# Attention of unit u-2 ahead of the scores of unit u, and both score masks ahead of the maxima

## The chip, the cores and the metric

The kernel runs on one core of one Trainium2 chip. The metric is the time of one execution on the device in microseconds (us); lower is better. The engines are TensorE (PE, whose weight loads have a row of their own, PEld), VectorE (DVE), ScalarE (ACT), GpSimd (POOL) and SyncE (SP), which here only issues DMAs. Each engine runs its own list of instructions in order and waits for others by semaphores.

## What is computed

Two layers of chunked cross-attention, each followed by a residual and a normalisation over time. Batch 16, 256 channels, 2048 time steps, 8 heads of 32, chunks of 64 time steps that attend only within themselves. All tensors are fp32.

```python
qh, kh, vh = proj(ctx, Wq, bq), proj(ctx, Wk, bk), proj(ctx, Wv, bv)   # per layer
scores = jnp.einsum('bnqhd,bnkhd->bnhqk', qh, kh) * scale
scores = scores + jnp.where(km[:, :, None, None, :] > 0, 0.0, NEG)
attn = jax.nn.softmax(scores, axis=-1)
out = jnp.einsum('bnhqk,bnkhd->bnqhd', attn, vh).reshape(N, T, C)
out = (out @ W_out.T + b_out).transpose(0, 2, 1) * masks + x
x = (out - mean_over_time(out)) * rsqrt(var_over_time(out) + EPS)
```

Queries, keys and values of both layers come from the same context, so that the attention of layer 1 doesn't depend on the result of layer 0; only the residual does.

## The kernel before

The time axis is cut into blocks of 512 steps: 4 blocks in each of 16 batches, 64 blocks. A block in one layer is a unit; unit u = 2i + l is block i in layer l, 128 units in all. Even units are layer 0, odd units layer 1.

Each engine's order is written out by hand, and units are software-pipelined. On PE `pe_block` (L378) does for each unit u, in this order: the scores of u (`score`, L321); the attention of u-2 (`attend`, L357); the first halves of the k and q projections of u+1 (`fill_qk`); the two transposes of the softmax of u-1 (`transposes`, L340); the second halves of k and q; the value projection of u+1 (`fill_v`); the output projection of u-2 (`fill_out`). PE's main loop goes over i = 2 to 62 (L415), two units a pass; blocks 0 and 1 and the end are written out. Projections split each fp32 operand in a high and a low part and make three passes.

The scores of a unit fill four banks of PSUM (`scores`). DVE adds the key mask out of PSUM into SBUF in two halves (`mask_scores`, L571) and takes each row's maximum (`maxima`, L582). POOL subtracts the maximum (`shift`), ACT takes the exponential (`exponentials`, L456), DVE sums and inverts (`sums`, `invert`), POOL multiplies (`divide`). PE then transposes the result into the same four banks of PSUM, which must have been read by both masks of unit u by then; ACT copies it to `softT` (`store_softT`, L450), which the attention reads. The attention writes the two banks `att`, which hold the value projection of unit u until ACT has copied it (`store_v`, L442). ACT and DVE take the attention's result as `o_hi` (L460) and `o_lo` (L560) for the output projection, and DVE takes that one out (`take_out`, L594).

The waits of the two functions that change places are these; and those of `transposes`, which writes over the scores, stand with them.

```python
# score(u), L322 to L328
pe.wait_ge(q_stored, 2 * u + 2)
pe.wait_ge(k_stored, 2 * u + 2)
reached(pe, masked, 2 * u)
reached(pe, softT_stored, 2 * u - 2)
# attend(u), called for u - 2, L360 to L365
pe.wait_ge(v_stored, 2 * u + 6)
pe.wait_ge(v_moved, 64 * (u + 1))
pe.wait_ge(softT_stored, 2 * u + 2)
# transposes(u, l, hf), called for u - 1, L341 and L344
pe.wait_ge(divided, 2 * u + hf + 1)
pe.wait_ge(masked, 2 * u + 4)
```

ACT's order for a unit (`act_block`, L478) is: `o_hi` of u-2, k half 0 of u+1, a normalisation, q half 0, exponential half 0 of u, `softT` half 0 of u-1, exponential half 1, k and q half 1, v half 0, in even units the split of the next block's context (`split_ctx_hi`, L422), `softT` half 1, v half 1. DVE's order (`dve_block`, L634) is: mask and maximum of half 0, mask and maximum of half 1, `o_lo`, sum and inverse of each half with statistics between them in odd units, the next key mask, take-out.

Of the kernel before, what the change touches and what calls it, by code (L numbers as in the profile page):

```python
# [33 lines left out]
HALVES = 2  # L34
# [5 lines left out]
UNITS = BLOCKS * LAYERS  # L40
# [9 lines left out]
def build_attention(nc, x, ctx_in, mask, w_in_t, b_in, w_out_t, b_out, out):  # L50
# [9 lines left out]
    with ExitStack() as es:  # L60
# [106 lines left out]
        def exists(index, count):  # L167
            return not isinstance(index, int) or 0 <= index < count
# [98 lines left out]
        def _(pe):  # L267
# [33 lines left out]
            def fill_v(u, l, half):  # L301

                if exists(u - 3, UNITS):
                    pe.wait_ge(o_lo_stored, 2 * u - 5 + half)
                project_values(l, half)
# [51 lines left out]
            def attend(u, l):  # L357

                if exists(u + 2, UNITS):
                    pe.wait_ge(v_stored, 2 * u + 6)  # L360
                else:
                    pe.wait_ge(o_lo_stored, 2 * u)
                pe.wait_ge(v_moved, 64 * (u + 1))
                pe.wait_ge(softT_stored, 2 * u + 2)
                pe.sem_inc(pe_waited)  # L365
                for p in range(PAIRS):
                    for c in range(2):
                        col = (2 * p + c) * CHUNK
                        for g in range(KT):
                            keys = slice(g * CHUNK, (g + 1) * CHUNK)  # L370
                            for rt in range(ROW_TILES):
                                d = slice(rt * HEAD_DIM, (rt + 1) * HEAD_DIM)
                                mm = nc.tensor.matmul(att[g][d, col:col + CHUNK], v_sb[l][keys, p, c, d],  # L373
                                                      softT[keys, p // HALF_PAIRS, c, p % HALF_PAIRS, rt, :],
                                                      start=True, stop=True)
                mm.then_inc(att_filled, 1)

            def pe_block(i):  # L378
                for l in range(LAYERS):
                    u = 2 * i + l  # L380
                    if exists(u, UNITS):
                        score(u)
                    if exists(u - 2, UNITS):
                        attend(u - 2, l)
                    if exists(u + 1, UNITS):
                        if l == 1:

                            pe.wait_ge(ctx_lo_ready, i + 2)
                        for bank in range(2):
                            fill_qk(u + 1, 1 - l, 0, bank)  # L390
                    if exists(u - 1, UNITS):
                        for hf in range(HALVES):
                            transposes(u - 1, 1 - l, hf)
                    if exists(u + 1, UNITS):
                        for bank in range(2):
                            fill_qk(u + 1, 1 - l, 1, bank)
                        for half in range(HALVES):
                            fill_v(u + 1, 1 - l, half)
                    if exists(u - 2, UNITS):
                        for m in range(KT):  # L400
                            fill_out(u - 2, l, m)
# [150 lines left out]
        def _(dve):  # L552
# [29 lines left out]
            def maxima(u, l, hf):  # L582
                dve.wait_ge(masked, 2 * u + hf + 1)
                nc.vector.reduce_max(top[:, l, hf, :], per_softmax(soft[l][:, hf]), AX.X).then_inc(topped, 1)  # L584
# [49 lines left out]
            def dve_block(i, b=None, norm0=False):  # L634
                r = i - 1
                before = b is not None
                for l in range(LAYERS):
                    u = 2 * i + l
                    for hf in range(HALVES):
                        mask_scores(u, l, hf)  # L640
                        maxima(u, l, hf)
                    if exists(u - 2, UNITS):
                        store_o_lo(u - 2, l)
                    sums(u, l, 0)
                    invert(u, l, 0)
                    if l == 1 and before:
                        dve.wait_ge(x_added, r + 1)
                        statistics(0, r, b)
                    sums(u, l, 1)
                    invert(u, l, 1)  # L650
                    if l == 1 and norm0:
                        dve.wait_ge(res1_added, r - ATT_RING + 1)
                        statistics(1, r - ATT_RING, b)
                    if l == 1 and exists(i + 1, BLOCKS):
                        make_key_neg(i + 1)
                    if before:
                        if l == 1 and norm0:

                            dve.wait_ge(res1_added, r - ATT_RING + 1)
                        elif l == 0 and exists(r - 1, BLOCKS):  # L660

                            dve.wait_ge(x_added, r)
                        take_out(l, r)
                if exists(i + 1, BLOCKS):
                    dve.wait_ge(key_neg_ready, i + 2)
# [182 lines left out]
```

## Time and profile before

| | |
|---|---|
| median of 3 runs | 2095.23 us (2094.86 to 2097.79) |
| profiled execution | 2094.93 us, span 2093.1 us |
| mean granted TensorE clock | 0.989 |
| busy: PE, PEld, DVE, POOL, ACT | 97%, 82%, 76%, 69%, 64% |
| DMA queues' share of 16 engines | 36.4% |
| chain that ended last | PE 95%, DVE 2%, issue 1% |

The span goes from the first to the last instruction. A row of a timeline has the start in us, the length in us, the engine, the line, the operation and its operands, and how many instructions of a kind were merged in it; brackets hold the engine's idle time ahead of it and what ended it ("issue" is time in which the engine waited for nothing that the profile shows). An engine's name with a q is its sequencer, which handles waits, registers and branches.

### The profile page before, as it was taken

Reading aid. Unit: us, or ns where it says so; the run is one execution under the profiler, and the core shown is the slowest. Engines: PE = TensorE matmul, PEld = TensorE weight load, DVE = VectorE, ACT = ScalarE, POOL = GpSimd, SP = SyncE. Lnnn points to the kernel's source line nnn. Section 1 sums busy time; section 2 is a strip of 40 time slices with the busy share of each in tenths; the row PEclk is TensorE's granted clock in tenths of the full one; section 3 lists DMA queues with packets and bytes.
Section 4 is the critical chain, followed back from the end, with each engine's and each line's share of the span. In section 5 each row is a group of like instructions: output and inputs, shape, how many; then the busy total and the mean of one; then the engine's idle time right before and its main releaser. Section 6 shows DMA issues by size and latency. Waiting matters only on the chain.

```text
span 2093.1 us, 104151 instructions
## 1 busy us (share of the span) xinstructions
PE 2025.5 (97%) x44544; PEld 1715.3 (82%) x44544; DVE 1600.6 (76%) x2002; ACT 1335.6 (64%) x1849; POOL 1445.6 (69%) x744
## 2 busy tenths in 40 slices
PE   6989999999999999999999999999999999999993
PEld 5778888888888888888888888888888888888882
DVE  4666877877877877877877877878778778778777
ACT  4555666666666676676676666666666666666654
POOL 4556676676776776676676776777777776776764
PEclk9999999999999999999999999999999999999997
DMA  4232333443432443443343443343333333333323
GB/s 114 65 94 69 101 93 87 114 113 85 114 114 85 111 116 86 108 119 87 105 117 91 105 114 94 105 112 96 105 107 102 103 102 108 103 99 111 103 78 122
DMA packets 246430, 212.31 MB, mean 101 GB/s; under 512 B 48768, under 2 KB 180352, under 8 KB 246400
## 3 DMA queue, kind: packets, MB, share of 16 engines
q1 hardware_dynamic: 246400, 211.88, 36.4%
q8 instruction: 22, 0.36, 0.1%
q14 instruction: 8, 0.07, 0.0%
HBM read 111.16 MB, written 33.55 MB: 69 GB/s over the span
## 4 chain that ended last, share of the span: by engine, by line
PE 95%; DVE 2%; issue 1%; ACT 0%; POOL 0%; DMA 0%; ACTq 0%; DVEq 0%; SPq 0%; POOLq 0%
PE proj L270 53%; PE scores L336 9%; PE att L270 9%; PE att_ps L270 9%; PE scores L352 7%; PE att L373 5%; PE att_ps L373 4%; DVE res L607 0%; DVE stats L614 0%; DMA res<-w_in_t_dram 0%; DVE soft L576 0%; DVE total L588 0%; ACT res L472 0%; DVE o_lo L563 0%; DVE att L599 0%
## 5 line engine op out<-in xcount | busy, mean ns | idle before, releaser
L738 POOL TENSOR_TENSOR soft<-soft,top 128x1024 f32<-128x1024 f32 x256 | 487.8, 1905 | 398.6 <-DVE top L584 398.6
L744 POOL TENSOR_TENSOR soft<-soft,inv_total 128x1024 f32<-128x1024 f32 x256 | 483.5, 1909 | 103.1 <-DVE inv_total L592 103.1
L465 ACT ACTIVATE o_hi<-att,bias_in 128x512 fp32r<-128x512 f32 x128 | 88.1, 688 | 554.9 <-PE att_ps L373 554.9
L576 DVE TENSOR_TENSOR soft<-scores,key_neg 128x1024 f32<-128x1024 f32 x256 | 312.3, 1220 | 110.8 <-PE scores L336 101.9
L588 DVE TENSOR_REDUCE total<-soft 128x16 f32<-128x1024 f32 x256 | 311.2, 1216 | 88.5 <-ACT soft L458 88.5
L270 PE MATMUL proj<-ctx_hi,w_in_lo 128*128 128x512 f32 x1024 | 350.8, 424 | 18.2 <-DVE w_in_lo L670 10.8
L270 PE MATMUL proj<-ctx_hi,w_in_hi 128*128 128x512 f32 x1024 | 323.4, 397 | 0.0
L270 PE MATMUL proj<-ctx_lo,w_in_hi 128*128 128x512 f32 x1024 | 322.8, 396 | 0.0
L584 DVE TENSOR_REDUCE top<-soft 128x16 f32<-128x1024 f32 x256 | 312.4, 1220 | 8.8
L458 ACT ACTIVATE soft<-soft 128x1024 f32<-128x1024 f32 x256 | 269.9, 1054 | 2.3 <-POOL soft L738 2.2
L599 DVE SCALAR_TENSOR_TENSOR masked_out<-proj,bias_out,mask 128x512 f32<-128x512 f32 x128 | 96.1, 751 | 219.2 <-PE proj L270 219.2
L454 ACT ACTIVATE softT<-scores 128x1024 f32<-128x1024 f32 x256 | 259.6, 1015 | 0.3 <-PE scores L352 0.3
L270 PEld LDWEIGHTS proj<-ctx_lo,w_in_hi 128*128 128x128 f32 x1024 | 194.1, 190 | 46.0
L270 PEld LDWEIGHTS proj<-ctx_hi,w_in_hi 128*128 128x128 f32 x1024 | 194.1, 190 | 45.5
L270 PEld LDWEIGHTS proj<-ctx_hi,w_in_lo 128*128 128x128 f32 x1024 | 174.9, 190 | 61.9 <-DVE w_in_lo L670 10.8
L336 PEld LDWEIGHTS scores<-k,q 32*64 32x64 f32 x16384 | 186.5, 130 | 47.0 <-issue 46.9
L432 ACT ACTIVATE k<-proj,bias_in 128x512 f32<-128x512 f32 x256 | 175.5, 686 | 51.7 <-PE proj L270 51.7
L336 PE MATMUL scores<-k,q 32*64 32x64 f32 x16384 | 204.1, 232 | 1.1 <-ACT q L439 0.7
L472 ACT ACTIVATE res<-res,neg_mean_rstd,rstd (+1 forms) x244 | 183.7, 804 | 18.1 <-POOL neg_mean_rstd L773 18.1
L373 PE MATMUL att_ps<-softT,v 64*32 64x64 f32 x8192 | 186.2, 225 | 7.1 <-issue 7.1
L373 PE MATMUL att<-softT,v 64*32 64x64 f32 x8192 | 181.6, 225 | 8.0 <-issue 2.9
L439 ACT ACTIVATE q<-proj,bias_q 128x512 f32<-128x512 f32 x256 | 174.5, 681 | 14.4 <-PE proj L270 13.9
(55 smaller groups left out, 3889.9 us busy)
## 6 DMA issues: line engine op xcount, KB each, us to landing
v<-v_new SPq DMA_DIRECT2D x512, 128.0 KB, 2.5
ctx_raw<-ctx_dram SPq DMA_DIRECT2D x64, 512.0 KB, 6.0
mask<-mask_dram SPq DMA_DIRECT2D x128, 256.0 KB, 3.5
x_raw<-x_dram SPq DMA_DIRECT2D x64, 512.0 KB, 5.1
out_dram<-res SPq DMA_DIRECT2D x64, 512.0 KB, 2.7
key_mask<-mask_dram SPq DMA_DIRECT2D x128, 64.0 KB, 2.7
res<-w_in_t_dram SPq DMA_DIRECT2D x2, 768.0 KB, 6.0
res<-w_out_t_dram SPq DMA_DIRECT2D x2, 256.0 KB, 4.8
```

Source lines behind the costliest of these rows:

```text
L270: mm = nc.tensor.matmul(dst, w, m, start=(j == 0), stop=(j == len(products) - 1))
L336: mm = nc.tensor.matmul(scores[c * CHUNK:(c + 1) * CHUNK, rt, col:col + CHUNK], q_sb[rows, g, tok], k_sb[rows, g, tok], start=True, stop=True)
L373: mm = nc.tensor.matmul(att[g][d, col:col + CHUNK], v_sb[l][keys, p, c, d], softT[keys, p // HALF_PAIRS, c, p % HALF_PAIRS, rt, :], start= ...
L432: nc.scalar.activation(k_sb[:, m, :], proj[0][:, :], ACT.Identity, bias=bias_in[:, l, KT + m:KT + m + 1]).then_inc(k_stored, 1)
L454: nc.scalar.activation(softT[:, hf], probsT[:, hf], ACT.Copy).then_inc(softT_stored, 1)
L458: nc.scalar.activation(soft[l][:, hf], soft[l][:, hf], ACT.Exp).then_inc(exp_done, 1)
L472: a = nc.scalar.activation(res[:, i % RES_RING, m, :], res[:, i % RES_RING, m, :], ACT.Identity, bias=neg_mean_rstd[:, l, m:m + 1], scale= ...
L576: nc.vector.tensor_tensor(soft[l][:, hf].rearrange("p r c g k -> p r (c g k)"), scores[:, :, hf * cols:(hf + 1) * cols], key_neg[:, hf].re ...
L584: nc.vector.reduce_max(top[:, l, hf, :], per_softmax(soft[l][:, hf]), AX.X).then_inc(topped, 1)
L588: nc.vector.reduce_sum(total[:, l, hf, :], per_softmax(soft[l][:, hf]), AX.X).then_inc(totalled, 1)
L738: nc.gpsimd.tensor_tensor(per_softmax(soft[l][:, hf]), per_softmax(soft[l][:, hf]), top[:, l, hf, :].unsqueeze(2).to_broadcast([P, SOFTMAX ...
L744: nc.gpsimd.tensor_tensor(per_softmax(soft[l][:, hf]), per_softmax(soft[l][:, hf]), inv_total[:, l, hf, :].unsqueeze(2).to_broadcast([P, S ...
```

## The change

In `pe_block` the attention of unit u-2 goes ahead of the scores of unit u. In `dve_block` both masks of a unit go ahead of both maxima. Nothing else changes: no instruction is added or removed, and all waits stay with their functions.

```diff
@@ -378,10 +378,10 @@
             def pe_block(i):
                 for l in range(LAYERS):
                     u = 2 * i + l
+                    if exists(u - 2, UNITS):
+                        attend(u - 2, l)
                     if exists(u, UNITS):
                         score(u)
-                    if exists(u - 2, UNITS):
-                        attend(u - 2, l)
                     if exists(u + 1, UNITS):
                         if l == 1:
 
@@ -638,6 +638,7 @@
                     u = 2 * i + l
                     for hf in range(HALVES):
                         mask_scores(u, l, hf)
+                    for hf in range(HALVES):
                         maxima(u, l, hf)
                     if exists(u - 2, UNITS):
                         store_o_lo(u - 2, l)
```

## Rows read from the trace of the kernel before

**Rows 1.** The page's first part: engine, busy us, share of the span, instructions.

```profile
PE 2025.5 (97%) x44544; PEld 1715.3 (82%) x44544; DVE 1600.6 (76%) x2002; ACT 1335.6 (64%) x1849; POOL 1445.6 (69%) x744
```

**Rows 2.** Waits, 300 to 1980 us: who waited for what, total us, times, longest.

```profile
PEld att L373 <- issue: 9.7, 53, 0.2
```

**Rows 3.** Timeline of PE's weight loads, an even unit and the next odd one.

```profile
1010.52 1.46 PEld L336 LDWEIGHTS scores<-k,q 32*64 32x64 f32 x128 [0.36 <-issue]
1012.16 0.14 PEld L373 LDWEIGHTS att<-softT,v 64*32 64x32 f32 x3 [0.18 <-issue]
...
1013.60 0.30 PEld L270 LDWEIGHTS proj<-ctx_hi,w_in_lo 128*128 128x128 f32 x2
...
1016.59 1.08 PEld L352 LDWEIGHTS scores<-ident,soft 64*128 64x128 f32 x32 [0.37 <-issue]
...
1026.34 1.46 PEld L336 LDWEIGHTS scores<-k,q 32*64 32x64 f32 x128 [0.36 <-issue]
1027.88 0.10 PEld L373 LDWEIGHTS att<-softT,v 64*32 64x32 f32 x1
...
1029.31 0.30 PEld L270 LDWEIGHTS proj<-ctx_hi,w_in_lo 128*128 128x128 f32 x2
...
1042.05 0.17 PEld L336 LDWEIGHTS scores<-k,q 32*64 32x64 f32 x8 [0.36 <-issue]
```

**Rows 4.** PE's sequencer by line in the same units: length ns, first and last start us.

```profile
L360 PEldq FUSED_REGOPS  x1: 46/46/46, 1011.8 to 1011.8; - x1
...
L365 PEldq EVENT_SEMAPHORE  x1: 51/51/51, 1012.1 to 1012.1; - x1
...
L322 PEldq ALU_OP  x1: 32/32/32, 1022.8 to 1022.8; - x1
...
L328 PEldq EVENT_SEMAPHORE  x1: 51/51/51, 1025.7 to 1025.7; - x1
...
L388 PEldq ALU_OP  x1: 36/36/36, 1029.1 to 1029.1; - x1
```

**Rows 5.** Timeline of the weight loads in the first unit, which has no attention.

```profile
20.94 1.46 PEld L336 LDWEIGHTS scores<-k,q 32*64 32x64 f32 x128
22.46 0.30 PEld L270 LDWEIGHTS proj<-ctx_hi,w_in_lo 128*128 128x128 f32 x2
```

**Rows 6.** Timeline of DVE, start of the odd unit.

```profile
1028.08 1.23 DVE L576 TENSOR_TENSOR soft<-scores,key_neg 128x1024 f32<-128x1024 f32 x1 [0.87 <-PE scores L336]
1029.34 1.22 DVE L584 TENSOR_REDUCE top<-soft 128x16 f32<-128x1024 f32 x1
1030.48 1.21 DVE L576 TENSOR_TENSOR soft<-scores,key_neg 128x1024 f32<-128x1024 f32 x1
```

**Rows 7.** Timeline of POOL in the odd unit.

```profile
1030.64 1.91 POOL L738 TENSOR_TENSOR soft<-soft,top 128x1024 f32<-128x1024 f32 x1 [0.66 <-DVE top L584]
1033.02 1.91 POOL L738 TENSOR_TENSOR soft<-soft,top 128x1024 f32<-128x1024 f32 x1 [0.48 <-DVE top L584]
1034.89 2.41 POOL L761 TENSOR_TENSOR res<-res,att  x1
```

**Rows 8.** Timeline of ACT in the even unit, from its second exponential on.

```profile
1019.71 1.06 ACT L458 ACTIVATE soft<-soft 128x1024 f32<-128x1024 f32 x1
1020.66 0.68 ACT L432 ACTIVATE k<-proj,bias_in 128x512 f32<-128x512 f32 x1
1021.23 0.69 ACT L439 ACTIVATE q<-proj,bias_q 128x512 f32<-128x512 f32 x1
1022.33 0.60 ACT L446 ACTIVATE v_new<-att 128x512 f32<-128x512 f32 x1 [0.41 <-PE att L270]
1023.67 1.06 ACT L426 ACTIVATE ctx_hi<-ctx_raw 128x1024 fp32r<-128x1024 f32 x1 [0.74 <-PE att_ps L270]
...
1025.54 0.59 ACT L446 ACTIVATE v_new<-att_ps 128x512 f32<-128x512 f32 x1
```

**Rows 9.** Timelines of ACT and PEld at the end: an attention that waited.

```profile
2047.75 1.02 ACT L454 ACTIVATE softT<-scores 128x1024 f32<-128x1024 f32 x1
...
2048.99 0.14 PEld L373 LDWEIGHTS att<-softT,v 64*32 64x32 f32 x3 [0.93 <-issue]
```

## Prediction

> **What bounds the kernel now.** I read the busy shares first. TensorE (PE) is busy for 97% of the span and no other engine for more than 76% [rows 1]; then its weight loads in order of time, because weight loads and not matmul ends show where the array stands still. In the steady loop PE waits for nobody: its only gaps are at changes of work. A load of scores comes 0.36 us after the last load of the output projection, a first transpose 0.37 us after a projection, and before the attention there is a gap of 0.18 us in every second unit only [rows 2, 3]. So there is almost no waiting to win back. The change can move the time only through what PE does at its seams, through a new wait on PE, and at the end of the program.
>
> A unit takes 15.82 us on PE when it is even (layer 0) and 15.71 us when it is odd (1010.52 to 1026.34, and from there to 1042.05, where the next slot begins) [rows 3]. I call such a stretch a slot, and S the first weight load of the scores in it.
>
> **Part one: the seams on PE.** The swap removes no matmul and adds none; the attention issues no DMA. What moves is the work of PE's sequencer (waits and register arithmetic), which shows as PEldq. Between scores and attention it now runs four instructions in an even slot (L360 to L365, a tenth of a microsecond apart) and three in an odd one; the first starts when the scores have almost ended, the attention's first load follows the last by 0.06 us [rows 3, 4]. With four, scores to attention takes 1.64 us (1010.52 to 1012.16), with three 1.54 (1026.34 to 1027.88) [rows 3]. The sequencer is thus not far ahead of the array here, and its fourth instruction costs 0.1 us.
>
> After the change these instructions of the attention stand behind the output projection, whose seam of 0.36 us covers them. What comes uncovered are those of the scores: four in either slot (L322, two of L175, L328) [rows 4], since `score` waits for more semaphores than `attend`. Today they run while the output projection computes, at 1022.8 to 1025.7, ahead of 1026.34 [rows 3, 4]. After an attention the sequencer comes free 1.2 us from its first load (1027.9 to 1029.1, L388) [rows 3, 4]; four instructions up to a load are 1012.16 - 1011.8 = 0.36 to 0.38 us. So attention to scores should take 1.2 + 0.38 = 1.58 us. Scores straight to a projection is seen in the first unit: 20.94 to 22.46, 1.52 us [rows 5]. Together 3.10 us, against 3.08 in the even slot (1010.52 to 1013.60) and 2.97 in the odd (1026.34 to 1029.31) [rows 3]: +0.02 and +0.13, or +0.15 us a pair of slots.
> No row shows the attention followed by scores. Lower end: the four are hidden, and attention to scores takes the 1.43 us of attention to projection (1027.88 to 1029.31) [rows 3]; then 2.95 us, -0.13 and -0.02, -0.15 a pair. Upper end: one instruction more in each slot, +0.35 a pair. I take +0.15, since the rows of the same sequencer after the same attention (L388) are the nearest.
>
> The Trainium skill's page "TensorE: Matmul & The Clock Gate" (Part 1, "Architectural detail") gives TensorE's engine queue a depth of 64. With that much queued behind an attention, the sequencer would be done well before the array and the four instructions would be free: the lower end. The row of L388, only 1.2 us after the attention's start, speaks against it for these small matmuls.
>
> **Part two: the softmax chain starts later in the slot, and a wait of PE moves forward.** S lies 1.58 us later in the slot, and the first maxima wait for both masks. From S, by starts of the rows: first mask +1.74 (1026.34 to 1028.08); second mask +1.14 later (the step from a maximum to the independent mask behind it), first maximum another +1.14, done +1.22 later: S + 5.24 [rows 3, 6]. Subtraction on POOL 0.08 later (1030.56 to 1030.64), S + 5.32, 1.91 long; the second follows at once, 1.87 later (1033.02 to 1034.89 is that step), done at S + 9.10 [rows 6, 7]. In the present order it waits for the second maximum; then it will not, and POOL's two subtractions take back 0.5 us. ScalarE (ACT) runs a fixed order; its second exponential can start at S + 9.13. From there by ACT's own steps: k +0.95, q +0.57, v half 0 +0.58 (q's 0.69 less the tenth by which ACT's instructions overlap), context split +0.49, and from there 1.87 to the store of v half 1, 0.59 long [rows 8]. That is S + 13.59 + 0.59 = S + 14.18. Now v's store waits for PE (there are gaps in front of both 1022.33 and 1023.67); then ACT runs through, since the context split needs values complete at S + 1.52 + (1023.67 - 1013.60) = S + 11.6 and gets there at S + 11.72 [rows 3, 8].
>
> In the even slot this store is the last thing that the next attention waits for (`v_stored`, because the attention overwrites the banks that hold v). Today scores stand between, and the attention begins at 1027.88, 1.75 us after the store ended at 1026.13 [rows 3, 8]. After the swap it would begin, unhindered, where scores begin now: S + 1.52 + (1026.34 - 1013.60) = S + 14.26. From the end of an ACT store to an attention that waits for it are 0.22 us (2048.77 to 2048.99) [rows 9]. So the attention starts at S + 14.40: PE stands 0.14 us. Ten steps rounded to 0.01 can be off by 0.02, so I take 0.12, with 0 and 0.3 as ends. Behind this wait on PE's queue stand scores and everything else of the odd slot; everybody waits with it. In the odd slot ACT has no context split, 1.06 us long, and is early by about that [rows 8].
>
> **Who else is close.** The transposes wait for the second mask. It ends at S + 4.10, plus 0.22 at most; the projection in front of them lets them start at S + 1.52 + 2.99 (1013.60 to 1016.59) = S + 4.51 [rows 3, 6]. Putting both masks first is what makes this fit: with a maximum between them it would be S + 5.4 and PE would stand most of a microsecond. VectorE (DVE) is not the bound: before its first mask it stands idle for scores, and its later work (o_lo, sums, key mask) moves back by 1 to 1.6 us into such idle time; the key-mask loads that SP queues behind it, and the v moves behind those, have a slot in hand. The k store that frees a bank for the output projection ends at S + 10.76, against a need near S + 11.6. ACT gets the attention 1.6 us earlier, but its next step waits for the projection, which is not earlier: no gain.
>
> **The end of the program.** PE's loop makes 61 passes of two units; six units stand outside. After the last scores no projection hides the softmax chain, so its lateness counts: 1.58 us for the attention in front, 1.14 for the maximum behind the second mask, +2.7. Ends: +1.5 and +4.
>
> **Sum.** (0.15 + 0.12) x 61 = 16.5, + 2.7 = +19.2 us. The profiled execution took 2094.93 us (span 2093.1, 1.8 around it), the median of the runs 2095.23. 2094.93 + 19.2 = 2114.1; I say 2114.
>
> **Rivals.**
> (a) The sequencer is ahead after all and v arrives in time: -0.15 x 61 = -9.2, + 2.7: 2088, faster. One mechanism decides it, how early PE's sequencer finishes issuing the attention: if at or before 1.05 us from its start instead of 1.2, the four instructions end inside the 0.2 us that such a seam costs anyway. For it: the even slot's extra 0.1 us does vanish behind the output projection. Against it: the times of L360 and L388.
> (b) It is even: the seams get cheaper but the wait on v is there (-0.03 x 61 + 2.7 = +0.9), 2096. For it: the two terms come from different rows and can miss separately.
> (c) The new waits are larger: 0.3 for v and the seams at their upper end, 0.65 x 61 + 4 = +44 at most; in the middle, 0.42 x 61 + 4 = +30: 2125. For it: ACT now has no slack from the exponential to the last store, so any slip there reaches PE.
> That the change does not do what it says can be ruled out: the order on each engine is written out by hand.
>
> **Chances.** Forecast 2114 (2103 to 2121): 0.60. (c): 0.18. (b): 0.12. (a): 0.10. The range leaves out most of (a) and the far end of (c): 2092 to 2128. What a measurement can tell from no change is 0.2%, 4.2 us. Faster 0.08, within 0.2% 0.12, slower 0.80, from the same cases.
>
> **What would show it.** Right: attention to scores near 1.58 us in both slots, four PEldq instructions between; a gap before the attention of the odd slot longer than 0.36 us, ended by the ACT store of v; the even slot's v stores without idle time before them; transposes still 0.37 us behind their projection; slots of some 15.85 us (even, plus the wait) and 15.85 (odd). Wrong: attention to scores at 1.43; no wait on v; a wait of the transposes on the second mask. My weakest step is the wait on v: 0.1 us on a chain of 14.

## The result, and the profile after

The change makes the kernel slower: 2126.81 us (median; 2124.22 to 2130.08) against 2095.53 us (2094.86 to 2097.79) for the kernel before, beside which it ran. The ratio is 1.0148, 95% interval 1.0136 to 1.0160, which is +31.3 us. The forecast was 2114, +19.2, with a range of 2092 to 2128. The profiled execution took 2130.08 us, its span 2128.3.

The page's first part and the head of its fourth, the kernel after: busy us per engine, and the share that each engine has in the chain of work that ended last.

```profile
PE 2041.3 (96%) x44544; PEld 1725.6 (81%) x44544; DVE 1599.4 (75%) x2002; ACT 1327.5 (62%) x1849; POOL 1432.4 (67%) x744
...
PE 40%; POOL 27%; issue 21%; DVE 7%; ACT 3%; POOLq 1%; DMA 0%; DVEq 0%; ACTq 0%; SPq 0%
```

And the same head of the kernel before:

```profile
PE 95%; DVE 2%; issue 1%; ACT 0%; POOL 0%; DMA 0%; ACTq 0%; DVEq 0%; SPq 0%; POOLq 0%
```

No other engine has become busier [rows 1]. But the chain that ends last ran 95% through PE before, and now less than half of it does: the rest goes through other engines, POOL's softmax instructions above all. That is a sign of a new wait on PE; which one it is, the waits and the experiments tell.

Waits of the kernel after, 300 to 1980 us: who waited for what, total us, times, longest.

```profile
PEld att L373 <- issue: 46.8, 105, 0.7
...
PEld scores L336 <- issue: 25.1, 105, 0.3
...
PE att L373 <- ACT v_new L446: 4.1, 13, 0.3
PE scores L352 <- DVE soft L576: 0.8, 4, 0.3
```

Before, the attention had 53 gaps with 9.7 us in all [rows 2]. Now each of 105 has one. Most of it is the 0.36 us of a seam with the output projection, which stood in front of the scores before [rows 3]: 105 x 0.36 = 37.8. The other 9.0 us are real waits: about 0.1 us in some forty even slots, and more in thirteen others, the ones that the third line names. They turn out to be every eighth unit (18, 26, ... 114): the even unit in which DVE comes from a batch's aggregation of its statistics. It works on the second block of the next batch; for short it is called the first even unit of a batch here, as in the expectations.

Timeline of PE's weight loads after the change, to be read against [rows 3]: an odd unit, an even one, the start of the next odd one; then the scores of the next even unit.

```profile
1012.80 0.15 PEld L373 LDWEIGHTS att<-softT,v 64*32 64x32 f32 x5 [0.47 <-issue]
1014.37 1.47 PEld L336 LDWEIGHTS scores<-k,q 32*64 32x64 f32 x128 [0.23 <-issue]
1015.91 0.30 PEld L270 LDWEIGHTS proj<-ctx_hi,w_in_lo 128*128 128x128 f32 x2
...
1018.89 1.08 PEld L352 LDWEIGHTS scores<-ident,soft 64*128 64x128 f32 x32 [0.36 <-issue]
...
1028.65 0.12 PEld L373 LDWEIGHTS att<-softT,v 64*32 64x32 f32 x4 [0.36 <-issue]
1030.20 1.48 PEld L336 LDWEIGHTS scores<-k,q 32*64 32x64 f32 x128 [0.23 <-issue]
...
1044.58 0.15 PEld L373 LDWEIGHTS att<-softT,v 64*32 64x32 f32 x5 [0.47 <-issue]
...
1061.99 1.54 PEld L336 LDWEIGHTS scores<-k,q 32*64 32x64 f32 x128 [0.23 <-issue]
1063.60 0.30 PEld L270 LDWEIGHTS proj<-ctx_hi,w_in_lo 128*128 128x128 f32 x2
```

Attention to scores is 1.57 and 1.55 us, with a gap of 0.23 us ahead of the scores' first load; the seam of before had 0.18 us in even slots and none in odd ones [rows 3]. The attention of the odd slot has a gap of 0.47 instead of 0.36, twice. The scores of most even slots, such as the last one shown, take 1.61 us to the projection instead of 1.54.

From the first weight loads of all these stretches I formed means over units 17 to 119, in us (an even slot ends, and an odd one begins, behind the output projection):

| | seam pair | of it attention to scores | projection to transposes | output projection to next slot | slot |
|---|---|---|---|---|---|
| before, even | 3.07 | - | 2.99 | 2.99 | 15.82 |
| after, even | 3.16 | 1.56 | 2.98 | 3.09 | 16.00 |
| before, odd | 2.97 | - | 2.99 | 2.99 | 15.72 |
| after, odd | 3.12 | 1.58 | 2.99 | 2.99 | 15.87 |
| before, first even of a batch | 3.07 | - | 3.00 | 3.00 | 15.89 |
| after, first even of a batch | 3.15 | 1.56 | 3.16 | 3.35 | 16.45 |

The seam pair is attention and scores together, in either order, up to the projection. An ordinary pair of slots went from 31.54 to 31.87, +0.33: seams +0.09 and +0.15, output projection +0.10. A first pair of a batch gains another 0.39 or so on top: its transposes start 0.15 late, and its output projection is followed by a longer wait.

Across the program the two profiled executions differ by 2130.08 - 2094.93 = 35.2 us. The fourth output projection starts at 123.94 us before and at 130.40 after, 6.5 later; the last stretch, from the loop's last output projection on, is 75.97 us before and 79.45 after, 3.5 longer; the 25.2 in between are the slots (60 pairs x 0.33 = 20 and 13 x 0.39 = 5).

What of the 6.5 us at the start is the change's? The windows view of the stretch from 60 to 128 us, of before, of after and of the experiment ctx_last, which has the order of after (columns: window, length, busy PE, PEld, DVE, ACT, POOL, granted clock, DMA share, GB/s):

```profile
60.00:128.00 68.00, 59.01 (x1185) 49.51 (x1185) 37.52 (x47) 31.98 (x44) 36.18 (x18) 0.92 0.27 75
```

```profile
60.00:128.00 68.00, 57.82 (x1092) 48.08 (x1092) 38.14 (x47) 32.29 (x44) 36.88 (x19) 0.87 0.28 74
```

```profile
60.00:128.00 68.00, 60.13 (x1099) 50.44 (x1096) 39.67 (x50) 33.94 (x46) 39.48 (x20) 0.92 0.28 75
```

The granted clock is a mean of two levels, 2.4 GHz (1.0) and 1.2 GHz (0.5); in this first pass through the program PE stops for the blocks that are not filled yet, and the lower level stands at such stops and behind them. In before, PE is busy for none of the 4 us from 108 to 112, where the clock is 0.71, and the clock is 0.50 from 112 to 116; in after, PE is busy for 2.02 us from 112 to 116 and for 1.21 from 116 to 120, with 0.58 and 0.50. There is more of it in this execution of after, 0.87 against 0.92. In the experiments below with the order of after, the fourth output projection starts anywhere from 123.3 us (two_more) to 129.6 (swap_only), in those with the order of before from 124.6 to 126.0. Each of these is one execution of one kernel, so that the 6.5 us of a single pair can't be called the price of the order. If slots and end cost the same in every execution, 31.3 - 25.2 - 3.5 = 2.6 us of the median's difference are left for the start: an estimate, which no run separates.

### The profile page after: what moved, and what is told of

Its sections match the earlier page's. It is cut to its first block, busy times and chain, and to the rows that moved or that the text cites. A ratio compares the mean times of both kernels' runs of the same rounds, so it can differ in the third digit from the quotient of the medians.

```text
span 2128.3 us, 104151 instructions
## 1 busy us (share of the span) xinstructions
PE 2041.3 (96%) x44544; PEld 1725.6 (81%) x44544; DVE 1599.4 (75%) x2002; ACT 1327.5 (62%) x1849; POOL 1432.4 (67%) x744
## 4 chain that ended last, share of the span: by engine, by line
PE 40%; POOL 27%; issue 21%; DVE 7%; ACT 3%; POOLq 1%; DMA 0%; DVEq 0%; ACTq 0%; SPq 0%
PE proj L270 22%; POOL soft L745 9%; POOL soft L739 8%; PE scores L336 4%; POOL res L756 4%; PE att L270 4%; PE att_ps L270 3%; DVE total L588 3%; POOL res L762 3%; PE scores L352 3%; POOL ctx_lo L734 3%; ACT soft L458 2%; PE att L373 2%; PE att_ps L373 2%; DVE stats L614 1%
## 5 line engine op out<-in xcount | busy, mean ns | idle before, releaser
L739 POOL TENSOR_TENSOR soft<-soft,top 128x1024 f32<-128x1024 f32 x256 | 482.4, 1905 | 549.4 <-DVE top L584 549.4
L745 POOL TENSOR_TENSOR soft<-soft,inv_total 128x1024 f32<-128x1024 f32 x256 | 483.2, 1908 | 69.6 <-DVE inv_total L592 69.6
L576 DVE TENSOR_TENSOR soft<-scores,key_neg 128x1024 f32<-128x1024 f32 x256 | 301.6, 1220 | 247.7 <-PE scores L336 234.9
L584 DVE TENSOR_REDUCE top<-soft 128x16 f32<-128x1024 f32 x256 | 299.0, 1210 | 0.0
L336 PEld LDWEIGHTS scores<-k,q 32*64 32x64 f32 x16384 | 193.2, 130 | 42.5 <-issue 42.0
L373 PEld LDWEIGHTS att<-softT,v 64*32 64x32 f32 x8192 | 161.7, 105 | 57.0 <-issue 57.0
L599 DVE SCALAR_TENSOR_TENSOR masked_out<-proj,bias_out,mask 128x512 f32<-128x512 f32 x128 | 96.1, 751 | 119.2 <-PE proj L270 119.2
```

Source lines behind the costliest of these rows:

```text
L336: mm = nc.tensor.matmul(scores[c * CHUNK:(c + 1) * CHUNK, rt, col:col + CHUNK], q_sb[rows, g, tok], k_sb[rows, g, tok], start=True, stop=True)
L576: nc.vector.tensor_tensor(soft[l][:, hf].rearrange("p r c g k -> p r (c g k)"), scores[:, :, hf * cols:(hf + 1) * cols], key_neg[:, hf].re ...
L739: nc.gpsimd.tensor_tensor(per_softmax(soft[l][:, hf]), per_softmax(soft[l][:, hf]), top[:, l, hf, :].unsqueeze(2).to_broadcast([P, SOFTMAX ...
L745: nc.gpsimd.tensor_tensor(per_softmax(soft[l][:, hf]), per_softmax(soft[l][:, hf]), inv_total[:, l, hf, :].unsqueeze(2).to_broadcast([P, S ...
```

## The experiments

Each is one short edit; unless it says otherwise, of the kernel after. Times are medians, ratios are to the kernel before, which ran on the same chip.

**swap_only: the new order on PE without the masks' reordering.**

```diff
                     for hf in range(HALVES):
                         mask_scores(u, l, hf)
-                    for hf in range(HALVES):
                         maxima(u, l, hf)
```

> Attention ahead of the scores, but each half's maximum behind its own mask as before. Theory (the second mask gates the transposes, and both masks first is what saves them): from the first load of the scores the second mask ends at 1.74 + 1.25 + 1.14 + 1.22 = 5.35 us, the transposes can follow at 5.5, the projection in front lets them start at 4.5: PE stands 1.0 us in each slot, some 126 us, and the wait on v disappears because ACT's chain then ends ahead of PE: 2126.8 + 126 - 9 = about 2240. Rival (the mask order is only a side matter, the loss comes from the swap's seams): about 2127, no wait of the transposes on the mask.

Measured 2248.63 us, ratio 1.0727 (1.0705 to 1.0748). Its transposes:

```profile
1022.52 1.11 PEld L352 LDWEIGHTS scores<-ident,soft 64*128 64x128 f32 x32 [1.50 <-issue]
...
1039.39 1.11 PEld L352 LDWEIGHTS scores<-ident,soft 64*128 64x128 f32 x32 [1.31 <-issue]
```

The gap ahead of the transposes is 1.31 and 1.50 us instead of 0.36: PE waits about 1 us in each slot for the second mask, which stands behind a maximum. With both masks first this is gone from the ordinary slots. The two halves of the change belong together, as the forecast had it ("PE would stand most of a microsecond").

**masks_only: the masks' reordering without the swap** (an edit of the kernel before).

```diff
                     for hf in range(HALVES):
                         mask_scores(u, l, hf)
+                    for hf in range(HALVES):
                         maxima(u, l, hf)
```

> Only the masks go ahead of the maxima; scores stay ahead of the attention. Theory (all of the loss comes from the attention's place): the seams are those of before, the first subtraction of POOL starts 1.1 us later but the second at once behind it, so that ACT's last store of v moves by under 0.1 us and PE never waits: 2095, within 3 us of the kernel before. Rival (the later first maximum itself delays softmax, v and PE): 2105 or more, with a wait of PE on ACT.

Measured 2100.43 us, 1.0023 (1.0013 to 1.0032): 4 to 5 us slower than the kernel before, where none was expected. The means have it in one place: scores to attention in the even slot is 1.705 us instead of 1.64; 61 x 0.065 = 4.0. SyncE's and PE's timelines of this kernel at one even slot:

```profile
1012.23 1.51 PEld L336 LDWEIGHTS scores<-k,q 32*64 32x64 f32 x128 [0.36 <-issue]
```

```profile
1012.29 1.46 SPq L187 DMA_DIRECT2D key_mask<-mask_dram  x2
```

The scores' loads take 1.51 us instead of 1.46 [rows 3]. Before, the two key-mask loads were issued from 1010.11 on, 0.41 us ahead of the scores that started at 1010.52 [rows 3]; now they begin 0.06 us after them, since the key-mask step on DVE that frees their buffer comes later. The second issue thus falls well inside the scores, and within the scores there is a gap of 0.06 to 0.1 us some 0.1 us behind it.

**masks_keyload_later: is it these loads?** masks_only, with the key-mask loads behind SyncE's v moves.

```diff
+                if exists(r + 1, BLOCKS):
+                    move_values(2 * r + 2, 0)
                 if exists(r + 2, BLOCKS):
                     sp.wait_ge(key_neg_ready, r + 2)
                     load_key_mask(r + 2)
-                if exists(r + 1, BLOCKS):
-                    move_values(2 * r + 2, 0)
```

> As the kernel with only the masks moved (2100.4), but SP issues the two loads of the key mask behind the four moves of v instead of ahead of them. Theory (the 0.06 us by which even scores became longer there is a stall of PE that follows the issue of the second key-mask load by 0.1 us, which had moved from 0.43 to 0.9 us into the scores): even scores fall from 1.38 back to 1.325 us, -0.06 x 61 = -4 us: 2096.5. Rival (it comes from the masks' own place): no change, 2100.

Measured 2095.91 us, 0.9996 (0.9986 to 1.0005). The loads moved to 1017.30, and the scores are as long as before:

```profile
1011.04 1.46 PEld L336 LDWEIGHTS scores<-k,q 32*64 32x64 f32 x128 [0.36 <-issue]
1012.67 0.15 PEld L373 LDWEIGHTS att<-softT,v 64*32 64x32 f32 x5 [0.18 <-issue]
```

```profile
1014.26 2.60 SPq L203 DMA_DIRECT2D v<-v_new  x4
1017.30 1.47 SPq L187 DMA_DIRECT2D key_mask<-mask_dram  x2
```

So the place of these two issues costs the even scores 0.06 us in this order. Through what they hold PE up was not found. The key mask on DVE takes 1.64 to 1.65 us (median) in masks_only and here, as in after (see keyneg_early), and lengthens no slot in them.

**waits_first: the seam.** The scores' waits and the increment that ends them (four sequencer instructions) stand ahead of the attention instead of between attention and scores.

```diff
-            def score(u):
+            def score_waits(u):
                 pe.wait_ge(q_stored, 2 * u + 2)
...
                 pe.sem_inc(pe_waited)
+
+            def score(u):
                 for p in range(PAIRS):
...
+                    if exists(u, UNITS):
+                        score_waits(u)
                     if exists(u - 2, UNITS):
                         attend(u - 2, l)
```

> As the changed kernel, but the four waits of the scores stand ahead of the attention's waits, so that no sequencer work lies between attention and scores. Theory (the sequencer's four instructions set this seam): attention to scores falls from 1.57 us to 1.43 in both units, -0.27 us a pair, -17 us: 2110; the wait on v stays as it is. Rival (the seam is the array's own, a change between two small tilings): no change, 2127.

Measured 2109.90 us, 1.0064 (1.0047 to 1.0081), 17 us below after. An even slot, and the next attention:

```profile
1019.12 0.12 PEld L375 LDWEIGHTS att<-softT,v 64*32 64x32 f32 x4 [0.36 <-issue]
1020.53 1.53 PEld L338 LDWEIGHTS scores<-k,q 32*64 32x64 f32 x128
...
1034.96 0.15 PEld L375 LDWEIGHTS att<-softT,v 64*32 64x32 f32 x5 [0.46 <-issue]
```

Attention to scores is 1.41 us and has no gap in front of the scores: the four sequencer instructions are what made it 1.57. Moved, they cost nothing behind the output projection. The wait ahead of the odd slot's attention stays, 0.46.

**two_more: the price of one such instruction.** Two more increments of the semaphore that `score` ends its waits with.

```diff
                 pe.sem_inc(pe_waited)
+                pe.sem_inc(pe_waited)
+                pe.sem_inc(pe_waited)
```

> As the changed kernel, with two more instructions for PE's sequencer (two increments of a semaphore that nobody waits for) between the scores' waits and the scores. Theory (what the sequencer runs between two blocks of small matmuls is paid in full, a tenth of a microsecond each): attention to scores 1.57 to 1.75 us or so in both units, +0.15 to +0.2 a unit, +18 to +25 us: 2145 to 2152. Rival (the sequencer has slack there and the seam is the array's): 2127.

Measured 2158.58 us, 1.0303 (1.0284 to 1.0323). An odd slot and the next even one:

```profile
1020.95 0.15 PEld L375 LDWEIGHTS att<-softT,v 64*32 64x32 f32 x5 [0.51 <-issue]
1022.87 1.48 PEld L338 LDWEIGHTS scores<-k,q 32*64 32x64 f32 x128 [0.58 <-issue]
...
1037.16 0.12 PEld L375 LDWEIGHTS att<-softT,v 64*32 64x32 f32 x4 [0.36 <-issue]
1039.02 1.48 PEld L338 LDWEIGHTS scores<-k,q 32*64 32x64 f32 x128 [0.53 <-issue]
```

Attention to scores grew from 1.56 and 1.58 us (means) to 1.86 and 1.90, 0.15 to 0.16 for each increment, and the gap ahead of the scores from 0.23 to 0.53 and 0.58. Each further sequencer instruction here lengthens the seam on PE. The expectation's price was 0.1, that of the register instruction at L360 [rows 4]; the measured time is 7 us above the end of its range.

**ctx_last: the wait on v.** On ACT, the context split of the even slot goes behind the store of v's second half.

```diff
                         store_v(u + 1, 0)
-                    if l == 0 and exists(i + 1, BLOCKS):
-                        split_ctx_hi(i + 1)
                     if exists(u - 1, UNITS):
                         store_softT(u - 1, 1)
                     if exists(u + 1, UNITS):
                         store_v(u + 1, 1)
+                    if l == 0 and exists(i + 1, BLOCKS):
+                        split_ctx_hi(i + 1)
```

> As the changed kernel, but in even units ACT splits the next block's context behind the second store of v instead of ahead of it, so that this store ends 0.5 to 1 us sooner. Theory (0.10 us in an ordinary pair of units and 0.35 us in a batch's first pair are a wait of PE on that store): the stretch of the output projection in even units falls from 3.09 and 3.35 us to 2.99, -0.10 x 46 - 0.35 x 15 = -10 us: 2117. Rival (the longer gap is a seam of its own, output projection to attention): no change, 2127.

Measured 2114.74 us, 1.0091 (1.0074 to 1.0108), 12 us below after. Two attentions in a row, of an even and an odd slot:

```profile
1018.09 0.12 PEld L373 LDWEIGHTS att<-softT,v 64*32 64x32 f32 x4 [0.36 <-issue]
...
1033.93 0.12 PEld L373 LDWEIGHTS att<-softT,v 64*32 64x32 f32 x4 [0.36 <-issue]
```

Both gaps are the bare 0.36 of the seam, and the output projection's stretch is 2.991 us in all three kinds of slot, the first of a batch too (3.35 before this edit). So the wait on v is what both the 0.1 us and the 0.35 us at the end of the even slots were, and the context split's 1.06 us [rows 8] is what ACT had too much.

**waits_first_ctx_last: both.** The two edits above together.

```diff
+                    if exists(u, UNITS):
+                        score_waits(u)
                     if exists(u - 2, UNITS):
                         attend(u - 2, l)
...
                         store_v(u + 1, 1)
+                    if l == 0 and exists(i + 1, BLOCKS):
+                        split_ctx_hi(i + 1)
```

> Both cures in the changed kernel: the scores' waits ahead of the attention's, and the context split behind the second v store. Theory (seam and wait on v are separate and add): ordinary pairs fall from 31.87 to about 31.45 us, under the 31.54 of before; a batch's first pair keeps the wait of its transposes on the mask, 0.15 to 0.3 us; start and end stay some 8 us dearer: about 2126.8 - 17 - 12 = 2098. Rival (one hides behind the other): no better than the better of the two alone, 2110.

Measured 2098.44 us, 1.0009 (1.0000 to 1.0018). The two causes add up: 28 of the 31 us are gone. The odd slot is 15.69 us, the ordinary even one 15.75; the first even one of a batch is 16.09, because its projection still takes 3.30 us to the transposes.

**keyneg_early: why the first pair of a batch is worse.** In that slot, DVE's own steps in the kernel after:

```profile
964.03 1.64 DVE L555 TENSOR_SCALAR key_neg<-key_mask 128x512 f32<-128x512 f32 x1
965.59 1.40 DVE L599 SCALAR_TENSOR_TENSOR att<-proj,bias_out,mask 128x512 f32 x2
966.91 0.61 DVE L621 BATCH_NORM_AGGREGATE mean_var<-stats 128x2 f32<-128x24 f32 x4
...
968.32 2.35 DVE L576 TENSOR_TENSOR soft<-scores,key_neg 128x1024 f32<-128x1024 f32 x2 [0.39 <-issue]
```

beside POOL's normalising multiplication (L745), and what PE and ACT make of it:

```profile
961.61 3.77 POOL L745 TENSOR_TENSOR soft<-soft,inv_total 128x1024 f32<-128x1024 f32 x2
```

```profile
966.04 1.48 PEld L336 LDWEIGHTS scores<-k,q 32*64 32x64 f32 x128 [0.23 <-issue]
...
970.79 1.11 PEld L352 LDWEIGHTS scores<-ident,soft 64*128 64x128 f32 x32 [0.59 <-issue]
...
980.94 0.15 PEld L373 LDWEIGHTS att<-softT,v 64*32 64x32 f32 x5 [0.72 <-issue]
```

```profile
980.12 0.61 ACT L446 ACTIVATE v_new<-att_ps 128x512 f32<-128x512 f32 x1
```

In this slot DVE has a batch's aggregation and its small steps between the take-out (L599) and the first mask. The key mask ends at 965.67, 0.29 us after POOL's multiplication (961.61 + 3.77 = 965.38), and take-out and aggregation follow without idle time; the first mask starts 2.28 us after the scores' first load instead of 1.82 (mean of the other even slots); the transposes wait for the second mask (a gap of 0.59, not 0.36), the store of v ends at 980.73, and the attention follows 0.21 us later (a gap of 0.72). The same slot in the kernel before:

```profile
947.41 1.46 PEld L336 LDWEIGHTS scores<-k,q 32*64 32x64 f32 x128 [0.36 <-issue]
```

```profile
949.73 1.23 DVE L576 TENSOR_TENSOR soft<-scores,key_neg 128x1024 f32<-128x1024 f32 x1 [0.39 <-issue]
```

The first mask was as late there, 2.32 us, behind a take-out that had waited for PE; so DVE didn't idle for the scores in this slot before either. It cost next to nothing, since the attention stood between scores and projection: the second mask ended 5.95 us after the scores' first load (means of these 13 slots), the transposes came at 6.08, and v was stored 1.76 us ahead of the attention. After the change the transposes could come at 4.57, and the second mask ends at 4.63. The key mask's length over the whole program (line: ns minimum, median, maximum), before and after:

```profile
L555 DVE TENSOR_SCALAR key_neg<-key_mask x64: 363/1183/1372, 14.4 to 2018.2; 128x512 f32<-128x512 f32 x64
```

```profile
L555 DVE TENSOR_SCALAR key_neg<-key_mask x64: 364/1640/1823, 14.4 to 2051.5; 128x512 f32<-128x512 f32 x64
```

The same instruction takes 0.42 us as the program's first, with no POOL instruction beside it, and 0.36 to 0.38 in blocks 2 to 5, where it starts 0.16 us ahead of a POOL multiplication. In the steady loop of both kernels it starts within one and ends a fixed 0.28 us after it; it starts earlier relative to that end in the kernel after, so it is longer. The Trainium skill's page "SBUF — State Buffer" (section "SBUF: two separate sides") says that DVE and POOL share one port pair as an exclusive lock, which a POOL instruction and a DVE instruction in a 2-port mode or with two SBUF inputs take from each other: the one that starts first holds it for the whole instruction. The common end, and the short time where the key mask starts first, agree with it; no run here looks at the lock or at the key mask's mode. The experiment moves the key mask to where POOL is not multiplying, behind the masks of the odd unit.

```diff
                         mask_scores(u, l, hf)
+                    if l == 1 and exists(i + 1, BLOCKS):
+                        dve.wait_ge(masked, 2 * u + 2)
+                        make_key_neg(i + 1)
                     for hf in range(HALVES):
                         maxima(u, l, hf)
...
-                    if l == 1 and exists(i + 1, BLOCKS):
-                        make_key_neg(i + 1)
```

> As the changed kernel, but DVE makes the next key mask right behind the two masks of the odd unit, where POOL is idle, instead of at the unit's end, where POOL divides. Theory (the key mask takes 1.64 us there, against 1.18 before and 0.37 in the first blocks, because it cannot end until POOL's instruction has, and this lateness is what makes the first pair of each batch wait 0.15 us for the mask and 0.25 us more for v): the key mask takes 0.37 us, a batch's first even unit falls from 16.45 to 16.0 us, -0.45 x 15 = -6 us: 2121. Rival (the length is the operation's own and the batch's wait comes from the aggregation of the statistics): key mask still over 1 us, 2127 or more.

Measured 2130.08 us, 1.0160 (1.0145 to 1.0176): no gain. The line of the key mask and an odd slot's attention:

```profile
L555 DVE TENSOR_SCALAR key_neg<-key_mask x64: 420/427/807, 13.9 to 2038.7; 128x512 f32<-128x512 f32 x64
```

```profile
1041.06 0.15 PEld L373 LDWEIGHTS att<-softT,v 64*32 64x32 f32 x5 [0.58 <-issue]
```

The cause holds: the key mask takes 0.43 us, the first even slot of a batch falls from 16.45 to 16.08, and its projection takes 2.98 us to the transposes again. The total doesn't follow. The first maximum of the odd unit now starts 0.55 us later and with it all of the chain down to ACT's stores, and the odd slot's stretch of v becomes 3.04 us instead of 2.96 (the output projection behind it waits for a store of k by its code; that this is the cause was not tested). The wait on v in the even slots is 0.2 us instead of 0.1 (the gap of 0.58): their scores take 1.55 us to the projection instead of 1.60, and ACT's store of v is no earlier for it. An ordinary pair takes 31.98 instead of 31.87. The expectation left the odd unit out: half a microsecond on DVE at that place is half a microsecond on all of ACT's chain there.

**before_waits_even: is the seam a cost of the kernel before too?** There, in even slots, the attention's three waits go ahead of the scores.

```diff
+                    if l == 0 and exists(u - 2, UNITS):
+                        attend_waits(u - 2)
                     if exists(u, UNITS):
                         score(u)
                     if exists(u - 2, UNITS):
+                        if l == 1:
+                            attend_waits(u - 2)
                         attend(u - 2, l)
```

> The kernel before with one edit: in even units the attention's three waits stand ahead of the scores, so that the sequencer's work lies behind the output projection. Theory (sequencer instructions between two blocks of small matmuls are paid on PE): scores to attention in even units falls from 1.64 us to 1.53, -0.11 x 61 = -7 us: 2089, faster than both kernels. Rival (the 1.64 us come from the loop's branch or from code loading in even units): no change, 2095.5.

Measured 2091.06 us, 0.9973 (0.9962 to 0.9984): faster. Scores to attention in the even slot falls from 1.64 to 1.52 us, and the slot from 15.82 to 15.68. Some is lost again in the first slot of a batch, 15.85, where the transposes now meet a second mask that is late (3.13 instead of 3.00). That is 2 us above the expectation.

**all_cures: after, with all the cures together.** waits_first_ctx_last with SyncE's key-mask loads behind the v moves.

```diff
+                if exists(r + 1, BLOCKS):
+                    move_values(2 * r + 2, 0)
                 if exists(r + 2, BLOCKS):
...
+                        score_waits(u)
...
+                        split_ctx_hi(i + 1)
```

> The changed kernel with the scores' waits first, the context split behind the v store and the key-mask loads behind the v moves. Theory (the rest of the loss in the even unit is the stall behind the key-mask load): even scores to projection fall from 1.59 us to 1.53, -0.06 x 61 = -4 us from 2098.4: 2094.5. Rival: no change, 2098.5.

Measured 2096.96 us, 1.0008 (0.9999 to 1.0018), 2.5 above what was expected. The even scores still take 1.58 us to the projection, the odd ones 1.52. PE's and SyncE's timelines at one even slot:

```profile
1011.81 1.51 PEld L338 LDWEIGHTS scores<-k,q 32*64 32x64 f32 x128
```

```profile
1011.96 2.60 SPq L203 DMA_DIRECT2D v<-v_new  x4
```

The edit did not free the even scores of DMA issues: the v moves, which now come first, stand where the key-mask loads stood, one every 0.65 us from 0.15 us into the scores on. So this run doesn't test whether the issues make the even scores longer in the new order. In the traces, with 52 even slots of each counted, the two go together in the main, which proves nothing yet: where no such issue falls into the even scores (masks_keyload_later, best), or the second begins 0.44 us in (before), none of the 52 takes over 1.36 us from its first to its last weight load; where the second begins 0.8 to 0.95 us in, 52 do in masks_only and in all_cures, 44 in after and 27 in ctx_last; keyneg_early (0.69) and two_more (0.48) have 15 and 11.

**best: what the runs point to.** The order of before, with the attention's waits moved in even slots, both masks ahead of the maxima, and the key-mask loads behind the v moves.

```diff
+                    if l == 0 and exists(u - 2, UNITS):
+                        attend_waits(u - 2)
...
                         mask_scores(u, l, hf)
+                    for hf in range(HALVES):
                         maxima(u, l, hf)
...
+                if exists(r + 1, BLOCKS):
+                    move_values(2 * r + 2, 0)
                 if exists(r + 2, BLOCKS):
```

> Scores ahead of the attention, as before, with the attention's waits first in even units, both masks ahead of the maxima, and the key-mask loads behind the v moves. Theory (the first is worth 0.12 us in each even unit, the second the 0.14 us that a batch's first transposes wait for the mask once the seam is gone, the third keeps the masks' move free of the stall): even 15.68 and odd 15.71 us throughout: 2096 - 0.14 x 61 = 2087.5, and under the 2091 of the first alone. Rival (the parts hide one another): 2091 or more.

Measured 2087.58 us (2086.56 to 2088.41), 0.9963 (0.9949 to 0.9976): below both kernels. An even slot of it:

```profile
1039.44 1.46 PEld L336 LDWEIGHTS scores<-k,q 32*64 32x64 f32 x128 [0.36 <-issue]
1040.96 0.12 PEld L375 LDWEIGHTS att<-softT,v 64*32 64x32 f32 x4
...
1042.38 0.30 PEld L270 LDWEIGHTS proj<-ctx_hi,w_in_lo 128*128 128x128 f32 x2
...
1055.12 1.46 PEld L336 LDWEIGHTS scores<-k,q 32*64 32x64 f32 x128 [0.36 <-issue]
```

The gap of 0.18 us ahead of the attention [rows 2, 3] is gone, scores to projection takes 2.94 us instead of 3.08, and the first slot of a batch is as short as the others (15.68). Most of the gain is the seam of before_waits_even; the half of the change that reorders the masks, here together with the later loads, adds the first slots of the batches, 15.85 to 15.68.

## Why the prediction was right, and where it was short

The direction and the mechanism were right: nothing was there to win on PE, the seams got dearer, and ACT's last store became something that PE waits for. The rivals (a) and (b) fall with waits_first and two_more: PE's sequencer is not ahead behind an attention. The total was near rival (c)'s price, but not for its reason: neither the wait on v nor the seams are at their upper end. The forecast was 12 us short, and 2126.81 lies outside its own 2103 to 2121; that the wide range still holds it, by 1.2 us, is in part luck, since its upper end was priced by (c) and two of the terms that filled it, the first pairs of batches and the start, are not in the sum.

- **Attention to scores, forecast 1.58.** Measured 1.56 and 1.58. Four PEldq instructions stand between, as forecast, and the first of them (L322) starts 1.18 to 1.20 us after the attention's first load, where the forecast had 1.2; waits_first takes them away and the stretch falls to 1.42 and 1.43.
- **Scores to projection, forecast 1.52 from the first unit [rows 5].** Measured 1.54 in odd slots, 1.60 in even ones. This is the term that was mis-sized. The two seams together came to +0.09 in the even slot against +0.02, and to +0.15 in the odd against +0.13: +0.24 a pair instead of +0.15, 61 x 0.09 = 5.5 us. In the even slot, the key-mask loads of SP now fall into the scores (of the slot at 1061.99, the first is issued 0.04 us ahead of their start, the second 0.80 us behind it). The forecast named them only as having "a slot in hand"; it asked whether they come in time and not what they run beside. masks_keyload_later shows such a cost in the order of before; for the order of after it is not shown, since all_cures puts the v moves in the same place.
- **The wait on v, forecast 0.12, the weakest step.** Measured 0.10 in the ordinary even slots, and ctx_last takes exactly it away. The chain of fourteen microseconds came as worked out: from the scores' first load, the first maximum is done at 5.30 us (forecast 5.24), the second subtraction at 9.15 (9.10), the context split starts at 11.76 (11.72), the store of v ends at 14.23 (14.18) and the attention starts at 14.44 (14.40), means of the ordinary even slots. What is over, 0.04 to 0.06, is there from the first mask on. In the ACT rows at the end of the even slot that began at 996.80 the steps follow one another without idle time, as forecast:

```profile
1010.12 1.07 ACT L426 ACTIVATE ctx_hi<-ctx_raw 128x1024 fp32r<-128x1024 f32 x1
1011.07 1.03 ACT L454 ACTIVATE softT<-scores 128x1024 f32<-128x1024 f32 x1
1011.98 0.61 ACT L446 ACTIVATE v_new<-att_ps 128x512 f32<-128x512 f32 x1
```

  The store ends at 1012.59, and the attention starts at 1012.80, 0.21 us later; the forecast took 0.22 [rows 9].
- **"Transposes still 0.37 us behind their projection."** True of the ordinary slots (0.36 at 1018.89), false in the first even slot of each batch (0.59 at 970.79). The step that failed is the sentence that DVE stands idle for scores before its first mask and that its later work "moves back by 1 to 1.6 us into such idle time". It treated an average slot: in one slot in eight the aggregation stands there, and the first mask was half a microsecond late in the trace of before already (949.73). What the change takes away is the 1.5 us of attention that stood between and hid it. The lateness now comes from the key mask, which is 1.64 us long beside POOL's multiplication: the second mask reaches the transposes, and the last store of v is later by some 0.25 us against PE. About 0.39 us in 13 slots, 5 us, which the sum doesn't have.
- **The end of the program, forecast +2.7.** Measured +3.5, within the ends.
- **The start.** The sum has no term for it. The profiled execution shows +6.5 us; by the estimate above some 2.6 of them are in the median.

Put together in the profiled execution: seams 60 x 0.24 = 14.4, the wait on v 60 x 0.10 = 6.0, the first pairs of batches 5, the end 3.5, the start 6.5: 35.4 against 35.2 measured.

**Open.** Through what SP's DMA issues hold up PE's weight loads, whether they are what makes the even scores longer in the order of after, and what share of the start belongs to that order.

## What to carry to other kernels

Where an engine runs blocks of small instructions back to back, waits belong in front of the block that already has a seam to hide them: a swap of two blocks also swaps which one's waits are uncovered, and these are to be counted by row, at 0.10 to 0.15 us each. When a chain moves later by a whole block, look at the rows of the slot with the most work on each engine of the chain (here one in eight) instead of an average one, for lateness that costs nothing yet, and list what newly runs beside what: an instruction that only looks free in its place can be longer in another.

## What the runs showed of the hardware that was not expected

- A fixed instruction of DVE (the key mask, 128 x 512) took 0.42 to 0.43 us with no POOL instruction beside it (the program's first, and all in the loop of keyneg_early), 0.36 to 0.38 where it started 0.16 us ahead of a POOL multiplication, 1.18 in the loop of before and 1.64 in that of after; in these loops it starts within a POOL multiplication and ends 0.28 us behind it.
- Two more semaphore increments on PE's sequencer between two blocks of small matmuls cost 0.30 to 0.32 us: 0.15 each, against 0.1 for the register instruction of [rows 4].
- A pair of DMA issues on SyncE, 0.6 us each, inside the scores' 128 weight loads coincided with 0.06 to 0.1 us of standstill on PE; with the pair moved behind the v moves, the standstill was gone (masks_keyload_later).
